# Both output projections as a pipeline by token tiles, with the residual's addition on GpSimd

## The diff under test

Each tile of an output projection now goes through a chain of steps on four engines, and the steps of neighbouring tiles overlap. TensorE makes the tile in one of three PSUM pairs (the bias of layer 1 is one more matmul over 65 rows). VectorE takes its statistics from PSUM with bn_stats, GpSimd makes the reciprocal root, ScalarE writes the normalised tile, and GpSimd adds it to x one tile later. VectorE then takes the statistics of x, GpSimd works out the scales of the next LayerNorm, VectorE (layer 0) and ScalarE convert the row, TensorE transposes it, and ScalarE, no longer VectorE, copies it out. The first 8 tiles go all this way during the projection; the statistics and conversion of the other 8 stand in the up-projection's loop. The first four raw weights of each feed-forward are loaded, and the first four quantised, before the stage ends. In layer 1 the projection's weights, its bias and the sums of magnitudes for the ternary weights are made ready during the last head pair of the attention.

The diff, cut to its core (the old functions for statistics and what follows a projection, dve_stats, act_stats, dve_post, act_post and pe_oproj, go, with their calls):

```diff
+def po_pair(k, i):
+    return ff_pair(k, i + 1)
+def post_tensor(e, k, b):
+    attn, w, tag = ((k.attn, k.w_ob, "lnq"), (k.attn1, k.owT, "lnd"))[b]
+    rows = k.s[("v_nm", "v_at")[b]]
+    e.wait_ge(k.s[("w_o", "w_lo")[b]], 16)
+    if b:
+        e.wait_ge(k.s["v_ob"], 8)
+        e.wait_ge(k.s["v_al"], 5)
+    for i in range(NT):
+        if i % 4 == 0:
+            e.wait_ge(rows, 29 + i // 4)
+        if i == 1 and b == 0:
+            e.wait_ge(rows, 32)
+        if i >= 3:
+            e.wait_ge(k.s["a_pn"], 16 * b + i - 2)
+        for n2 in range(2):
+            out = po_pair(k, i)[:, n2 * 512:(n2 + 1) * 512]
+            for c in range(NCH):
+                m = e.matmul(out, attn[:, c * S + i * 128:c * S + (i + 1) * 128],
+                             w[:, c * D + n2 * 512:c * D + (n2 + 1) * 512],
+                             start=(c == 0), stop=(c == 7 and b == 0))
+            if b:
+                m = e.matmul(out, k.ones_b[0:65, :], k.oR[:, n2 * 512:(n2 + 1) * 512], start=False, stop=True)
+            m.then_inc(k.s["t_o"], 1)
+        if 5 <= i < 13:
+            if i == 5:
+                e.wait_ge(rows, 32)
+                if b:
+                    e.wait_ge(k.s["v_cp"], 32)
+            post_transpose(e, k, b, i - 5)
+        if i == 13 and b == 0:
+            e.wait_ge(k.s["a_b"], 1)
+            e.wait_ge(k.s["a_tp"], 7)
+            e.transpose(k.tp32, k.b1f[:], k.identF[0:32, 0:32]).then_inc(k.s["t_b"], 1)
+def post_transpose(e, k, b, t):
+    tag = FF[b]["tag"]
+    pt = k.tp_ps[t % 2]
+    e.wait_ge(k.s["a_lnx"], LN_BASE[tag] + t + 1)
+    if t >= 2:
+        e.wait_ge(k.s["a_tp"], 16 * b + t - 1)
+    for c in range(NCH):
+        m = e.transpose(pt[:, c * 128:(c + 1) * 128],
+                        k.tp_ln[tag][t % 2][:, c * 128:(c + 1) * 128], k.identB[:])
+    m.then_inc(k.s["t_tp"], 1)
+def post_statistics(e, k, b, i):
+    f, n = k.ffn[b], 16 * b + i
+    bn = k.pbn[i % 2]
+    if n >= 2:
+        e.wait_ge(k.s["v_pa"], n - 1)
+    for h in range(2):
+        e.wait_ge(k.s["t_o"], 2 * n + h + 1)
+        e.bn_stats(bn[:, h * 6:h * 6 + 6], po_pair(k, i)[:, h * 512:(h + 1) * 512]).then_inc(k.s["v_ps"], 1)
+    e.wait_ge(k.s["v_ps"], 2 * n + 2)
+    e.bn_aggr(f.pmv[:, 2 * i:2 * i + 2], bn[:]).then_inc(k.s["v_pa"], 1)
+def post_residual(e, k, b, i):
+    f, x = k.ffn[b], k.xs[:, i * D:(i + 1) * D]
+    if b == 0 and i % 4 == 0:
+        e.wait_ge(k.s[f"xr{i // 4}"], 64)
+    e.wait_ge(k.s["a_pn"], 16 * b + i + 1)
+    e.tensor_tensor(x, x, f.o[i % 2][:], ALU.add).then_inc(k.s["g_xa"], 1)
+def post_next(e, k, b, i):
+    f, n = k.ffn[b], 16 * b + i
+    bn = k.xbn[i % 2]
+    if n >= 2:
+        e.wait_ge(k.s["v_xg"], n - 1)
+    e.wait_ge(k.s["g_xa"], n + 1)
+    for h in range(2):
+        e.bn_stats(bn[:, h * 6:h * 6 + 6], k.xs[:, i * D + h * 512:i * D + (h + 1) * 512]).then_inc(k.s["v_xs"], 1)
+    e.wait_ge(k.s["v_xs"], 2 * n + 2)
+    e.bn_aggr(f.lmv[:, 2 * i:2 * i + 2], bn[:]).then_inc(k.s["v_xg"], 1)
+def post_quantise(e, k, t):
+    f = k.ffn[0]
+    e.wait_ge(k.s["g_ln"], t + 1)
+    if t >= 2:
+        e.wait_ge(k.s["a_lnx"], LN_BASE["lnq"] + t - 1)
+    e.tensor_scalar(f.xq[t % 2][:], k.xs[:, t * D:(t + 1) * D], f.lmv[:, 2 * t:2 * t + 1],
+                    f.lsc[:, t:t + 1], ALU.subtract, ALU.mult).then_inc(k.s["v_xq"], 1)
+def post_vector(e, k, b):
+    f = k.ffn[b]
+    for i in range(NT):
+        post_statistics(e, k, b, i)
+        if 2 <= i < 10:
+            post_next(e, k, b, i - 2)
+        if b == 0 and 3 <= i < 11:
+            post_quantise(e, k, i - 3)
...
+        if i >= 12:
+            ff_weight(e, k, b, i - 12)
+    if b == 0:
+        e.wait_ge(k.s["t_b"], 1)
+        e.tensor_copy(f.B16[:], k.tp32).then_inc(k.s["v_b"], 1)
+        e.wait_ge(k.s["v_b"], 7)
+def post_normalise(e, k, b, i):
+    f, n = k.ffn[b], 16 * b + i
+    e.wait_ge(k.s["g_pn"], n + 1)
+    if n >= 2:
+        e.wait_ge(k.s["g_xa"], n - 1)
+    e.activation(f.o[i % 2][:], po_pair(k, i), AF.Identity, bias=f.pnm[:, i:i + 1],
+                 scale=f.prs[:, i:i + 1]).then_inc(k.s["a_pn"], 1)
+def post_rows(e, k, b, t):
+    f, tag = k.ffn[b], FF[b]["tag"]
+    if t >= 2:
+        e.wait_ge(k.s["t_tp"], LN_BASE[tag] + t - 1)
+    row = k.tp_ln[tag][t % 2]
+    if b == 0:
+        e.wait_ge(k.s["v_xq"], t + 1)
+        e.activation(row[:], f.xq[t % 2][:], AF.Identity, scale=1.0 / 16.0).then_inc(k.s["a_lnx"], 1)
+    else:
+        e.wait_ge(k.s["g_ln"], 16 + t + 1)
+        e.activation(row[:], k.xs[:, t * D:(t + 1) * D], AF.Identity, bias=f.lnm[:, t:t + 1],
+                     scale=f.lsc[:, t:t + 1]).then_inc(k.s["a_lnx"], 1)
+def post_turned(e, k, b, t):
+    f = k.ffn[b]
+    e.wait_ge(k.s["t_tp"], LN_BASE[FF[b]["tag"]] + t + 1)
+    e.activation(f.xT[t // 8][:].rearrange("p (c k) -> p c k", k=1024)[:, :, (t % 8) * 128:(t % 8 + 1) * 128],
+                 k.tp_ps[t % 2].rearrange("p (c k) -> p c k", k=128), AF.Identity).then_inc(k.s["a_tp"], 1)
+def post_scalar(e, k, b):
+    f = k.ffn[b]
+    for i in range(NT):
+        post_normalise(e, k, b, i)
+        if 4 <= i < 12:
+            post_rows(e, k, b, i - 4)
+        if 6 <= i < 14:
+            post_turned(e, k, b, i - 6)
+        if b == 0 and i == 12:
+            e.wait_ge(k.s["v_b"], 3)
+            e.activation(k.b1f[:], k.b1i[:], AF.Identity, scale=0.25).then_inc(k.s["a_b"], 1)
+        if b == 0 and i >= 13:
+            ff_quant2_act(e, k, b, f, i - 13)
+    if b == 0:
+        ff_quant2_act(e, k, b, f, 3)
+def post_roots(e, k, b, i):
+    f, n, c = k.ffn[b], 16 * b + i, slice(i, i + 1)
+    e.wait_ge(k.s["v_pa"], n + 1)
+    e.tensor_scalar(f.pvv[:, c], f.pmv[:, 2 * i + 1:2 * i + 2], EPS_LN, None, ALU.add).then_inc(k.s["g_pp"], 1)
+    e.wait_ge(k.s["g_pp"], 2 * n + 1)
+    e.tensor_tensor(f.prs[:, c], f.pvv[:, c], k.nhalf[:, 0:1], ALU.pow).then_inc(k.s["g_pp"], 1)
+    e.wait_ge(k.s["g_pp"], 2 * n + 2)
+    e.tensor_scalar(f.pnm[:, c], f.pmv[:, 2 * i:2 * i + 1], f.prs[:, c], -1.0, ALU.mult,
+                    ALU.mult).then_inc(k.s["g_pn"], 1)
+def post_scales(e, k, b, t):
+    f, c, g = k.ffn[b], slice(t, t + 1), k.s["g_q"]
+    m = 2 * t if b == 0 else 32 + 6 * t
+    mean, var = f.lmv[:, 2 * t:2 * t + 1], f.lmv[:, 2 * t + 1:2 * t + 2]
+    e.wait_ge(k.s["v_xg"], 16 * b + t + 1)
+    e.tensor_scalar(f.lvv[:, c], var, EPS_LN, None, ALU.add).then_inc(g, 1)
+    if b:
+        e.tensor_tensor(f.lsv[:, c], var, k.phalf[:, 0:1], ALU.pow).then_inc(g, 1)
+        m += 1
+    e.wait_ge(g, m + 1)
+    e.tensor_tensor(f.lrs[:, c], f.lvv[:, c], k.nhalf[:, 0:1], ALU.pow).then_inc(g, 1)
+    e.wait_ge(g, m + 2)
+    if b == 0:
+        e.tensor_scalar(f.lsc[:, c], f.lrs[:, c], 16.0, None, ALU.mult).then_inc(k.s["g_ln"], 1)
+        return
+    e.tensor_scalar(f.liv[:, c], f.lsv[:, c], f.lrs[:, c], float(EPS_RMS), ALU.mult, ALU.add).then_inc(g, 1)
+    e.wait_ge(g, m + 3)
+    e.tensor_tensor(f.lsv[:, c], f.liv[:, c], k.mone[:, 0:1], ALU.pow).then_inc(g, 1)
+    e.wait_ge(g, m + 4)
+    e.tensor_tensor(f.lsc[:, c], f.lrs[:, c], f.lsv[:, c], ALU.mult).then_inc(g, 1)
+    e.wait_ge(g, m + 5)
+    e.tensor_scalar(f.lnm[:, c], mean, f.lsc[:, c], -1.0, ALU.mult, ALU.mult).then_inc(k.s["g_ln"], 1)
+def post_gpsimd(e, k, b):
+    for i in range(NT):
+        post_roots(e, k, b, i)
+        if i:
+            post_residual(e, k, b, i - 1)
+        if 3 <= i < 11:
+            post_scales(e, k, b, i - 3)
+    post_residual(e, k, b, 15)
...
 def ff_sync(e, k, b):
     f = k.ffn[b]
-    e.wait_ge(k.s["t_o"], NT * (b + 1))
-    for i in range(64):
+    if b == 0:
+        e.wait_ge(k.s["t_i"], l0_steps(k)[-1].n + 1)
+    for i in range(4 if b else 0, 64):
...
 def ff_gpsimd(e, k, b):
...
         e.dma_start(out=f.wq[i], in_=f.wb[i % NW][:]).then_inc(k.s[f"ws{i % NW}"], 16)
+        if i % 2 and 7 <= i < 23:
+            post_scales(e, k, b, 8 + (i - 7) // 2)
...
 def ff_vector(e, k, b):
...
-                weight(hc + AHEAD)
-                weight(hc + AHEAD + 1)
-                if 1 <= hg < 9 and b == 0:
-                    quantise(7 + hg)
-                if 3 <= hg < 11:
-                    dve_tp_evac(e, k, tag, f.xT[1], 5 + hg, 8)
+                ff_weight(e, k, b, hc + AHEAD)
+                ff_weight(e, k, b, hc + AHEAD + 1)
+                if 1 <= hg < 9:
+                    post_next(e, k, b, 7 + hg)
+                if 2 <= hg < 10 and b == 0:
+                    post_quantise(e, k, 6 + hg)
...
 def ff_scalar(e, k, b):
...
-                if 1 <= hg < 9:
-                    token_tile(7 + hg)
+                if 2 <= hg < 10:
+                    post_rows(e, k, b, 6 + hg)
+                if 4 <= hg < 12:
+                    post_turned(e, k, b, 4 + hg)
...
 def l1_sync(e, k):
...
+    for i in range(4):
+        e.wait_ge(k.s["t_s"], 64 * (7 + i // 2))
+        ff_raw(e, k, 1, i)
...
 def l1_gpsimd(e, k):
...
-    e.wait_ge(k.s["t_pv1"], 64 * 8)
-    e.wait_ge(k.s["v_at"], 32)
+        if j == 7:
```

(201 more changed lines are left out.)

223 lines of the change are left out of this document (21 added, 202 removed).

## What the kernel has to compute

```python
# layer 0: W_O is 1024 x 1024; q scales by 16 and rounds to int8
x = x + layernorm(attn0 @ W_O)
h = quantised_linear(q(layernorm(x)), w1, b1)          # 1024 -> 4096
...
# layer 1
x = x + layernorm(ctx @ out_w.T + out_b)
y = layernorm(x); y = y / (rms(y) + 1e-8)
h = gelu(y @ ternary(w_up).T)                          # 1024 -> 4096
...
# layernorm: (v - mean) / sqrt(var + 1e-5) over the 1024 features
# ternary: the weights divided by the mean of their magnitudes, rounded, cut to -1..1
```

## The kernel as it stood

| | |
|---|---|
| Time, median of 3 | 2670.84 us (2670.2 to 2671.42) |
| The profiled execution's own time | 2670.22 us |
| Span of its slowest core | 2668.4 us |
| Busy: TensorE / VectorE / ScalarE / GpSimd | 83% / 55% / 51% / 7% of the span |
| First output projection begins, up-projection after it begins | 606.06 us, 775.23 us |
| Last block of attention in layer 1 ends, up-projection begins | about 1990 us, 2179.49 us |

### Its profile

One profiled execution on the slowest core, in us unless ns is written; L12 is line 12 of the kernel. 1 busy time (PEld: TensorE's weight loads), 2 busy tenths in 40 slices (PEclk: granted clock), 3 DMA queues, 4 the chain that ended last, 5 costly groups with the idle time before them and its releaser, 6 DMA issues.

```text
span 2668.4 us, 37675 instructions; the slowest of 8 cores (2660.5 to 2668.4 us)
## 1 busy us (share of the span) xinstructions
PE 2204.8 (83%) x11920; PEld 859.4 (32%) x12051; DVE 1456.6 (55%) x2344; ACT 1364.4 (51%) x1417; POOL 182.6 (7%) x355
## 2 busy tenths in 40 slices
PE   2678888895559997998499999999966549999995
PEld 1322222222224443443243333333312124444442
DVE  2467677667866325402544565565546867645312
ACT  1256767682246423301309999999972246206502
POOL 2100000000001111000100000000000001122002
PEclk9799999997869999999599999999997869999997
DMA  7121000140046741221301222222220047742223
GB/s 180 20 54 25 15 15 15 23 133 0 4 147 213 253 157 49 71 75 44 48 9 52 65 68 64 68 68 64 64 57 15 0 128 220 259 162 72 80 71 146
DMA packets 134020, 218.40 MB, mean 82 GB/s; under 512 B 28755, under 2 KB 64387, under 8 KB 133830
## 3 DMA queue, kind: packets, MB, share of 16 engines
q1 hardware_dynamic: 98310, 168.27, 20.7%
q0 software_dynamic: 35520, 47.72, 7.6%
HBM read 180.56 MB, written 41.94 MB: 83 GB/s over the span
## 4 chain that ended last, share of the span: by engine, by line
PE 63%; DVE 16%; ACT 8%; issue 8%; DMA 3%; POOL 1%; DVEq 0%; ACTq 0%; POOLq 0%; SPq 0%
PE psA L985 10%; PE psB L1017 8%; PE psA L1017 8%; PE psB L985 5%; PE psB L1476 5%; PE psA L1526 4%; PE psA L598 4%; PE psB L1538 3%; PE psB L1542 3%; ACT pbuf L792 3%; PE psB L617 2%; PE psA L1501 2%; ACT pbuf L1704 2%; DMA w_krsb<-w_krs 2%; PE psB L621 2%
## 5 line engine op out<-in xcount | busy, mean ns | idle before, releaser
L1704 ACT ACTIVATE pbuf<-psA,negb 128x1024 bf16<-128x1024 f32 x512 | 549.0, 1120 | 33.2 <-PE psA L1526 31.7
L792 ACT ACTIVATE pbuf<-psA,nb 128x1024 bf16<-128x1024 f32 (+1 forms) x320 | 300.9, 984 | 115.2 <-PE psA L598 112.6
L985 PE MATMUL psA<-xT,wb 128*128 128x512 bf16 x1366 | 315.7, 385 | 24.6 <-DVE hscr L1228 15.2
L1017 PE MATMUL psA<-wb,hbuf 128*128 128x512 bf16 x1003 | 264.2, 381 | 2.4 <-DVE s_ss L1252 1.3
L1017 PE MATMUL psB<-wb,hbuf 128*128 128x512 bf16 x1006 | 263.9, 381 | 0.9
L1526 PE MATMUL psA<-qpair,kpair 64*128 64x512 bf16 x1024 | 200.3, 386 | 10.1 <-ACT pbuf L1704 4.4
L1538 PE MATMUL psB<-pbuf,v_km 128*64 128x512 bf16 x1024 | 200.4, 385 | 4.5 <-ACT pbuf L1704 0.4
L985 PEld LDWEIGHTS psA<-xT,wb 128*128 128x128 bf16 x1408 | 138.5, 99 | 192.5 <-issue 35.2
L1542 PE MATMUL psB<-pbuf,ones 128*64 128x512 bf16 x1024 | 198.2, 380 | 0.0
L712 DVE TENSOR_SCALAR pbuf<-pbuf 128x1024 bf16<-128x1024 bf16 (+1 forms) x320 | 118.9, 373 | 112.1 <-ACT pbuf L792 111.9
L872 POOL DMA_DIRECT2D wq_scr<-wb x128 | 73.8, 576 | 1182.1 <-ACT wb L1068 813.7
(11 more groups left out here) (236 smaller groups left out, 3003.1 us busy)
## 6 DMA issues: line engine op xcount, KB each, us to landing
wq_scr<-wb POOLq DMA_DIRECT2D x128, 256.0 KB, 4.6
wb<-wq_scr SPq DMA_DIRECT2D x128, 256.0 KB, 2.6
wraw<-w1t SPq DMA_DIRECT2D x32, 512.0 KB, 4.8
wraw<-w2t SPq DMA_DIRECT2D x32, 512.0 KB, 5.2
al_wf<-wupt SPq DMA_DIRECT2D x64, 256.0 KB, 2.8
al_wf<-wdnt SPq DMA_DIRECT2D x64, 256.0 KB, 2.6
wraw<-wupt SPq DMA_DIRECT2D x32, 512.0 KB, 5.8
wraw<-wdnt SPq DMA_DIRECT2D x32, 512.0 KB, 4.8
```

The source lines that it names most:

```text
L792: e.activation(k.pbuf[it.e % NP0][:].rearrange("p (h c) -> p h c", c=512)[:, :, it.off:512], slot.rearrange("p (h c) -> p h c", c=512)[:, ...
L985: mm = e.matmul(ff_pair(k, hc)[:, th * 512:(th + 1) * 512], f.wb[(p * 64 + 2 * hg + c // 4) % NW][:, (c % 4) * 256 + hx * 128:(c % 4) * 25 ...
L1017: return e.matmul(ff_bank(k, tt), f.hbuf[:, hc * 1024 + tt * 128:hc * 1024 + (tt + 1) * 128], w[:, (hc % 2) * 512:(hc % 2 + 1) * 512], sta ...
L1704: e.activation(k.pbuf1[n % NP1][:], k.psA[:, (n % 2) * 1024:(n % 2 + 1) * 1024], AF.Exp, scale=1.0, bias=k.negb[j % 2][:]).then_inc(k.s["a ...
```

## Forecast, written ahead of the run

The prediction took VectorE and ScalarE finishing one tile before the next, and the LayerNorm waiting for all 16, to bound both stages. Savings of 65 + 91 - 12 = 144 us gave 2527 us, between 2490 and 2567.

## Measured

The edit saved 6.0% of the run time.

The kernel takes 2511.32 us (median of 4, 2510.2 to 2511.96) against 2670.52 us before: a ratio of 0.9404, 95% interval 0.9388 to 0.942, or 159 us less. Executions in which one die was disturbed are left out of every time in this text.

The account below looks back on a forecast made before the run.

Parts of the forecast that it names:

- VectorE, one tile after another, and the LayerNorm behind them bound both stages: Both projection stages before: TensorE mostly waits for VectorE and ScalarE's tiles, then LayerNorm for all 16; 169 and 189 us.
- A middle tile of layer 0 is a loop from VectorE through GpSimd and back, about 8 us: Layer 0's projection after the change: slowest loop VectorE, GpSimd, VectorE, 7.5 us, about 8 with handoffs, for 8 tiles.
- GpSimd alone paces layer 1, 7.2 us a tile: Layer 1's projection: GpSimd alone sets a middle tile's pace, about 1.3 + 2.5 + 3.4 = 7.2 us with three powers.
- GpSimd's addition takes 2.5 us, twice VectorE's 1.2 us, and is on the path: Residual addition in a middle tile's loop: 1.2 us on VectorE, estimated at twice that, 2.5 us, on GpSimd.
- The way to the other side: GpSimd's addition at about 10 us would make the stages longer than before, near 2710 us; chance of slower 0.02.
- The tiles at both ends go at TensorE's pace, 4.9 us: The other 8 tiles of a projection go at TensorE's pace, 4.9 us each, about 40 us together.
- 65 were predicted: Layer 0's stage: about 64 + 40 = 104 us after the change, so 65 of 169 us saved.
- In layer 1 91 us are saved: Layer 1's stage: about 98 us, and load and bias broadcast leave the path; some 91 of 189 us saved.
- 98 were predicted: Layer 1's stage after the change: about 58 + 40 = 98 us.
- 12 us are given back in the up-projection's loop, where TensorE still bounds with less room: Up-projection's loop: the second 8 tiles' statistics and ScalarE's copies load it, costing 12 us; TensorE still bounds.
- The sum: Whole kernel: 65 + 91 - 12 = 144 us saved, giving 2527 us.

## Review

### Why the prediction was right

The prediction was 2527 us, between 2490 and 2567; measured were 2511.3 us. The main cause: before, a tile of a projection held VectorE for a round of 8.5 us, 16 times over, and on VectorE nothing of the next tile went on there. Two tiles begin in the chain of the kernel before:

```profile
...
629.41 1.21 DVE po_o L335
...
637.93 1.22 DVE po_o L335
...
```

Now statistics, root, normalising and addition are spread over VectorE, GpSimd and ScalarE, and neighbouring tiles overlap. From the last exponential of the attention to the up-projection's first matmul, layer 0 went from 175.3 to 104.0 us and layer 1 from 196.0 to 95.7 us. With the conversion of the first 8 tiles put behind the loop, as it stood before, the 16 tiles took 67 us in layer 0 and 74 us in layer 1, where they had taken 142 us each. With VectorE made to wait, before each tile's statistics, for the addition of the tile before, and all else as in the change, the kernel took 2586 us: some 75 of the 159 us are this overlap, and the other 85 us come from shorter steps and from what left the path, about 19 us of them the loading of layer 1's weights ahead of time (put back late, 2530.3 us).

**VectorE, one tile after another, and the LayerNorm behind them bound both stages.** Right. It was busy 137.7 of 169 us in layer 0, while TensorE had a granted clock of 0.74 there, in part at the lower level; after, VectorE is busy 47.9 of 98.5 us and the granted clock is 0.88.

**A middle tile of layer 0 is a loop from VectorE through GpSimd and back, about 8 us** (statistics, root, addition and scales, quantising). Right: 7.76 us. GpSimd was busy only 35.3 of 62 us there, so it is the loop and not GpSimd's work that sets the pace. With the quantising one tile later the stage fell from 98.4 to 87.2 us. In three of the tiles the round then was 5.9 us and not the 5.1 us of GpSimd's own steps, because the quantising now met GpSimd's addition and was held up by it (2.86 us in place of 0.81); the kernel gained 7 us (2504.4).

**GpSimd alone paces layer 1, 7.2 us a tile.** Right: 7.2 us, with GpSimd busy 48.1 of 58 us.

**GpSimd's addition takes 2.5 us, twice VectorE's 1.2 us, and is on the path.** Right in size, 2.37 us. The Trainium skill, "GPSIMD Engine Reference", section "Elementwise — side-by-side cycle accounting", has an f32 addition of 2048 elements 1.96 times as slow on GpSimd as on VectorE; the trace agrees, with 2.37 against 1.225 us, 1.9 times. Cut to 32 of its 1024 columns, the addition gave back 33 us (2478.2). The way to the other side, an addition of 10 us, needed four times what was measured. Moving it to GpSimd is no source of the gain: made by VectorE in the same pipeline, the kernel took 2504.3 us.

**The tiles at both ends go at TensorE's pace, 4.9 us.** The size was too large, and in layer 0 the pacemaker wrong. The 4.9 us were read from a first tile of the kernel before, made at a mean granted clock of 0.69, in part at the lower level; at 1.0 the 16 matmuls take 3.6 us. Early on in layer 0 GpSimd paces them, 3.8 us (root 1.4, addition 2.3); in layer 1 it is TensorE, 3.9 us with the bias's matmuls. That the two lie so close is luck. At the end they take longer: GpSimd's small operations take up to 1.3 us beside VectorE's preparations for the feed-forward, and one tile's matmuls, on the chain, take 5.9 us at a mean granted clock of 0.59. Together the 8 tiles took 36 us in layer 0 and not 40, and the 8 in the middle 62 and not 64. So layer 0's stage gave 71 us where 65 were predicted, and 2.5 more by its earlier start, 2.0 of them only because the cores compared differ.

**In layer 1 91 us are saved.** 100, from 196.0 to 95.7 us. The prediction counted from the load of the weights; before, that load began 7.0 us behind the last exponential, while now the first tile starts 0.8 us behind it. The stage itself is 95 us where 98 were predicted.

**12 us are given back in the up-projection's loop, where TensorE still bounds with less room.** 14.9 us were lost outside the stages, and the place was only half seen. In the first 60 us of layer 0's up-projection TensorE is busy all the time, so no wait cost anything there. 3.9 us were lost earlier, in the last head pair of layer 1's attention, where the weights loaded ahead come in beside others: the chain waits 9.45 us for one of those, and with the load put back late the stretch from layer 0's up-projection to the last exponential is 7.5 us shorter (median of the cores). The other 11.0 us were lost in layer 1's up-projection. From 2015.1 us on, TensorE was busy 53.9 of 60 us, against 59.7 in the first 60 us before. The waits there (in all, times, longest) show what held it:

```profile
...
ACT tp_lnf L442 <- POOL s_lnm L505: 18.7, 3, 7.1
...
PE psB L1085 <- ACT hbuf L1316: 3.8, 1, 3.8
...
```

ScalarE's row of the next tile stands in its queue ahead of the activation that frees TensorE's PSUM pair, and it waits for seven small operations of GpSimd. They are long here: the first takes 0.67 us on average, where it took 0.22 us during the projection. This is read from the waits; no run moved the row behind that activation.

**The sum.** 144 us predicted, 158.7 measured between the spans: 8 us more in layer 0, 9 us more in layer 1, 3 us more given back. The mechanism was right; every term came within 10 us, and both gains were put too low.

### What to carry to other kernels

Where one engine finishes a tile before it begins the next, first spread the tile's steps over the engines and let tiles overlap; then look for the loop that comes back to the first engine, since it can set the pace with every engine half idle. Work that is hidden in a pipeline has only been moved if it lands on the pipeline's slowest round: put behind the loop, 8 tiles' conversion made layer 0's stage 11 us shorter and layer 1's 11.5 us longer, and the total moved by 4 us. So it pays to ask for each stage alone. A load that is brought forward can hold up what is loaded there already: of the 25 us that the early load took off layer 1's stage, 7.5 came back in the attention. An operation in an in-order queue delays everything queued behind it, so it seems better to place what waits for a slow engine's small operations behind the work that frees TensorE; that last step was not tried here.

### What the runs showed of the hardware that was not expected

VectorE and GpSimd hold each other up in both directions. A 128x1 operation of GpSimd that takes 0.22 us took 1.03 us when it came up during VectorE's 1.20 us addition of two SBUF tiles, and ended 0.07 us after it. With the quantising one tile later, VectorE's tensor_scalar took 2.86 us in place of 0.81 when it came up during GpSimd's addition. In the kernel after, a VectorE tensor_scalar of 128x1024 f32 to int8, 0.69 us elsewhere, took 1.91 us when it began inside a GpSimd addition (VectorE, then GpSimd, in order of time):

```profile
...
681.87 1.91 DVE L1155 TENSOR_SCALAR wqi<-wraw 128x1024 int8<-128x1024 f32 x1
...
680.89 2.34 POOL L370 TENSOR_TENSOR xs<-xs,po 128x1024 f32<-128x1024 f32 x1
...
```

The addition ended at 683.23 us, the tensor_scalar 0.55 us later. A memset holds GpSimd up as well. On all 8 cores of the kernel after, GpSimd's 0.22 us operation took 1.20 us when VectorE's memset began 0.15 us behind it, and ended 0.14 us after the memset:

```profile
...
677.85 1.20 POOL L475 TENSOR_SCALAR s_pvv<-s_pmv 128x1 f32<-128x1 f32 x1 [2.66 <-DVE s_pmv L362]
...
678.00 0.91 DVE L407 MEMSET B2R<- 128x1024 bf16 x1 [0.16 <-issue]
...
```

The bn_stats that read PSUM took 0.67 to 0.70 us beside GpSimd's additions, as elsewhere, and held up nothing. The Trainium skill, "SBUF — State Buffer", section "Who interferes with whom", says that the two engines share one pair of ports, which whoever comes first keeps for the whole instruction, and that VectorE uses it with two SBUF inputs or in a two-port mode; the times of the addition and of the tensor_scalars, and the unmoved bn_stats, agree with it. That the tensor_scalar ran in such a mode no run shows; it went through 1024 columns in the 0.69 us in which bn_stats went through 512.
